# Local attention with eight straight-line bodies in place of a register loop, and four buffers for the expert rows in place of two

## The edit

The loop over a register is replaced on every engine by eight bodies with n as a constant. The expert rows get four buffers, chunk n in buffer n mod 4, each with a semaphore of its own, and the load of chunk n waits for the combine of chunk n - 4. SLOTS is 4.

```diff
--- before.py
+++ after.py
@@ -810,8 +810,7 @@
 
         s_dve = sem("s_dve")
         s_pool = sem("s_pool")
-        s_loaded = sem("s_loaded")
-        s_loaded_second = sem("s_loaded_second")
+        loaded = [sem(f"loaded{k}") for k in range(SLOTS)]
         edges = sem("edges")
         combined = Signal(sem("combined"), 1)
         stats_ready = Signal(sem("stats_ready"), 1)
@@ -844,10 +843,7 @@
 
         def steps(eng, body):
 
-            body(0)
-            with eng.Fori(1, BATCH - AHEAD) as n:
-                body(n)
-            for n in range(BATCH - AHEAD, BATCH):
+            for n in range(BATCH):
                 body(n)
 
         def has(n, ahead):
@@ -858,13 +854,10 @@
 
         @block.sync
         def _(sp):
-            routed_rows.load(sp, 0, s_loaded)
-            routed_rows.load(sp, 1, s_loaded_second, 1)
-            sp.wait_ge(combined.sem, combined.at(0, 1))
-            routed_rows.load(sp, 2, s_loaded)
-            with sp.Fori(3, BATCH) as n:
-                sp.wait_ge(combined.sem, combined.at(n - 1, 1))
-                routed_rows.load(sp, n, s_loaded)
+            for n in range(BATCH):
+                if n >= SLOTS:
+                    sp.wait_ge(combined.sem, combined.at(n - SLOTS, 1))
+                routed_rows.load(sp, n, loaded[n % SLOTS], n % SLOTS)
 
         @block.gpsimd
         def _(pool):
@@ -995,11 +988,7 @@
 
             def take_stats(n):
 
-                if isinstance(n, int) and n == 1:
-                    routed_rows.combine(dve, own, n, s_loaded_second, 1, combined, slot=1)
-                else:
-                    routed_rows.combine(dve, own, n, s_loaded, 1 if isinstance(n, int) and n == 0 else n, combined)
-
+                routed_rows.combine(dve, own, n, loaded[n % SLOTS], n // SLOTS + 1, combined, slot=n % SLOTS)
                 if isinstance(n, int) and n in (1, 2):
                     dve.wait_ge(scales_ready.sem, scales_ready.at(n - 1, 1))
                 for t in range(T):
@@ -1498,7 +1487,7 @@
             experts(nc, 0, BATCH - 1, everything, sems, preparation)
         kT = sb("kT", [P, SEQ + WIN - 1])
         vT = sb("vT", [P, BATCH * VW])
-        rows = sb("rows", [P, 2, TOPK, T, D])
+        rows = sb("rows", [P, SLOTS, TOPK, T, D])
         routed_rows = RoutedRows(X, yt_d, gate, mhalf, eps, rows)
         everything = locals()
         window_attention(nc, X, routed_rows, everything)
```

## The program it belongs to

```python
x = x + gated_attention(layernorm(x))
x = x + ffn(layernorm(x))
x = x + window_attention(layernorm(x))     # the change acts here
x = x + ffn(layernorm(x))

def window_attention(h):                   # 16 heads of 8, window of 7 tokens
    q, k, v = h @ w_q + b_q, h @ w_k + b_k, h @ w_v + b_v
    # for each token: the keys and values of the 7 tokens around it
    scores = einsum('bhsd,bhskd->bhsk', q, k_win) / sqrt(8)
    attn = softmax(where(valid, scores, -inf))
    return einsum('bhsk,bhskd->bhsd', attn, v_win) @ w_o + b_o

def ffn(h):                                # 8 experts, each token goes to 2
    base = silu(h @ base_w1) @ base_w2
    top_w, top_i = top_k(softmax(h @ router_w), 2)
    return base + sum over the two of top_w * (silu(h @ exp_w1[e]) @ exp_w2[e])
```

## Where the time went without the edit

| | before |
|---|---|
| median of 3 runs | 882.76 us (882.75 to 883.5) |
| the profiled execution's own time | 884.05 us |
| its span | 882.3 us |
| PE, PEld busy | 662.5, 489.3 us |
| DVE, ACT, POOL busy | 563.5, 441.7, 440.0 us |
| mean granted TensorE clock | 0.885 of full speed |
| window attention stage | about 405 to 598 us of the span |

### Its profile

One profiled execution on the slowest core, in us unless ns is written; L12 is line 12 of the kernel. 1 busy time (PEld: TensorE's weight loads), 2 busy tenths in 40 slices (PEclk: granted clock), 3 DMA queues, 4 the chain that ended last, 5 costly groups with the idle time before them and its releaser, 6 DMA issues. The chain is left out here.

```text
span 882.3 us, 17396 instructions
## 1 busy us (share of the span) xinstructions
PE 662.5 (75%) x5854; PEld 489.3 (55%) x5854; DVE 563.5 (64%) x1222; ACT 441.7 (50%) x605; POOL 440.0 (50%) x548
## 2 busy tenths in 40 slices
PE   2978998874779999960799888882369149999910
PEld 1433544443778999950355555552359149999910
DVE  4777777773776666643488888754676126766616
ACT  1544667653656777741422222105658127777704
POOL 5942436666372666661333333324577725666620
PEclk9998999996989999985889999986579669999965
DMA  7900000011032333312000000000031122333219
GB/s 207 275 2 0 1 1 25 25 34 40 25 98 67 90 92 92 90 50 71 25 24 25 24 24 0 1 1 0 22 101 53 51 67 59 95 89 94 73 39 268
DMA packets 69213, 53.29 MB, mean 60 GB/s; under 512 B 8656, under 2 KB 62672, under 8 KB 68880
## 3 DMA queue, kind: packets, MB, share of 16 engines
q1 hardware_dynamic: 54064, 29.95, 13.3%
q0 software_dynamic: 9088, 18.70, 6.3%
q10 hardware_dynamic: 5984, 3.61, 1.4%
HBM read 29.47 MB, written 24.87 MB: 62 GB/s over the span
## 5 line engine op out<-in xcount | busy, mean ns | idle before, releaser
L1669 POOL DMA_INDIRECT yt<-ffn_ys,ffn_xg x156 | 149.3, 957 | 116.3 <-DVE ffn_ys L1810 91.3
L1680 ACT ACTIVATE ffn_psH<-ffn_psH,scal 128x1024 f32<-128x1024 f32 x110 | 119.6, 1088 | 124.1 <-PE ffn_psH L1864 65.6
L1878 PE MATMUL ffn_psY<-W,ffn_hh 128*128 (+1 forms) x1760 | 167.7, 220 | 1.8 <-DVE ffn_hl L1796 1.8
L1796 DVE SCALAR_TENSOR_TENSOR ffn_hl<-ffn_psH,scal,ffn_hh 128x1024 f16<-128x1024 f32 x110 | 141.1, 1283 | 33.1 <-ACT ffn_hh L1686 27.4
L1878 PE MATMUL ffn_psY<-W,ffn_hl 128*128 (+1 forms) x880 | 159.8, 220 | 0.0
L184 POOL DMA_INDIRECT xg<-xs,slots x128 | 126.1, 985 | 66.4 <-issue 32.8
L1878 PEld LDWEIGHTS ffn_psY<-W,ffn_hh 128*128 128x128 f16 x1760 | 145.4, 98 | 7.4 <-issue 2.0
L1686 ACT ACTIVATE ffn_hh<-ffn_psH,scal 128x1024 f16<-128x1024 f32 x110 | 122.5, 1113 | 3.6
L1860 PE MATMUL ffn_psH<-ffn_xT,W 128*128 128x256 f16 x936 | 115.2, 273 | 0.3
L1860 PEld LDWEIGHTS ffn_psH<-ffn_xT,W 128*128 x936 | 85.7, 98 | 11.8 <-issue 1.1
L1878 PEld LDWEIGHTS ffn_psY<-W,ffn_hl 128*128 128x128 f16 x880 | 86.5, 98 | 0.0
(11 more groups left out here) (226 smaller groups left out, 1099.2 us busy)
## 6 DMA issues: line engine op xcount, KB each, us to landing
ffn_xg<-xg SPq DMA_DIRECT2D x78, 129.0 KB
staged_w<-in_exp_w SPq DMA_DIRECT2D x16, 256.0 KB, 5.1
rows<-yt SPq DMA_DIRECT2D x16, 256.0 KB, 3.1
fin_rows<-yt SPq DMA_DIRECT2D x16, 256.0 KB, 5.3
yt<-ffn_ys,ffn_xg POOLq DMA_INDIRECT x156
xg<-filler SPq DMA_DIRECT2D x16, 129.0 KB
X<-in_x SPq DMA_DIRECT2D x8, 256.0 KB, 4.8
xg<-xs,slots POOLq DMA_INDIRECT x128, 2.3
```

The lines of the kernel that those rows point to most:

```text
L1669: pool.indirect_dma_start(out=yt_d, out_offset=bass.IndirectOffsetOnAxis(ap=xg[:, k % LOADS, t, 2 * D:].bitcast(u32), axis=0), in_=ys[:, k ...
L1680: act.activation(psH[i % 2][:], psH[i % 2][:], ACT.Silu, scale=scal[:, 3:4]).then_inc(silued, 1)
L1796: dve.scalar_tensor_tensor(hl[:, i % RING], psH[i % 2][:], scal[:, 4:5], hh[:, i % RING], ALU.mult, ALU.subtract).then_inc(low, 1)
L1878: last = pe.matmul(psY[i % 2][:, t * D:(t + 1) * D], h[:, i % RING, rows], w, start=(c == 0 and k == 0), stop=(c == FC - 1 and k == 2))
```

## Forecast, written ahead of the run

The prediction took a ring of short hand-overs between engines to bound the local attention stage, with no engine full. Register savings in four looped bodies, 0.52 + 0.52 + 0.50 + 0.43 = 2.0 us, took 882.8 to 880.8 us, range 878.8 to 883.0.

## On the chip

Run time stayed within half a per cent, down by 0.41%.

The changed kernel takes 879.61 us (median; 878.78 to 881.2) against 883.2 us for the kernel before (882.75 to 885.3): a ratio of 0.9959, 95% interval 0.9948 to 0.997, so 3.6 us less, with 2.6 to 4.6 in the interval. The profiled execution took 879.14 us with a span of 877.4, where the one before took 884.05 with 882.3.

A forecast was written before the change was run, and what follows sets the result against it.

The forecast's parts named there:

- No engine is full, and the hand-overs set the pace: Local attention body, about 20.8 us: TensorE matmuls busy 18.6, VectorE 18.2; short hand-overs between PE, ACT, DVE and POOL set the pace.
- Where the price lies: Looped local attention bodies: half a microsecond each, read as the registers' computed addresses and waits and the return to the loop's start.
- the ring: Local attention stage: the closed chain of short hand-overs between PE, ACT, DVE and POOL, claimed to pace a body of about 20.8 us.
- VectorE's longer idle time at the boundary: Between bodies, waiting for the first bank of probabilities: 0.83 us after body 0, 1.03 after a loop body, showing the register price.
- the sum 0.52 + 0.52 + 0.50 + 0.43: Four looped local attention bodies, each brought to body 0's 20.29 us: 2.0 us saved, all on the path.
- The row buffers buy nothing: Expert row loads: extra buffers gain nothing, since the only wait for rows is 18.10 us before the first combine, the first load.
- Some tenths were allowed for the first load: Start of the row loads: loads 2 and 3, right behind 0 and 1, may delay the first by some tenths of a microsecond.
- The other side: Extra code fetched, crowded first loads or another expert-stage clock pattern cost 4 us and more, giving 885; chance of slower 0.07.

## Afterwards

### Why the prediction was right in its direction and low in its size

**The main cause.** The gain comes from taking the register loop out of the stage. The first five of its eight bodies (0, straight-line already, and 1 to 4, the loop) took 103.41 us in the kernel before and take 100.94 with straight-line code, 2.47 us less; with straight-line bodies and the old two buffers the whole kernel took 879.65 us, the same as the changed kernel's 879.61, against 883.2 before. The 2.47 us are 0.62 us for each of the four bodies that were looped, and they are shown; the rest of the 3.6 us goes with the loops too, but is not placed (below).

**No engine is full, and the hand-overs set the pace: right.** The prediction said that neither TensorE (18.6 us of matmuls in a body of 20.8) nor VectorE (18.2) bounds the body. With the register loop kept on VectorE alone a looped body took 20.53 us, with it kept on the three other engines 20.46, with it nowhere 20.19 and everywhere 20.81. Each part costs, and the two sums over the five bodies, 1.37 and 1.10 us, add up to the 2.47. The Trainium skill, page "Perfetto Trace Analysis", section "Identifying the Most-Contended Engine", looks for the bottleneck by occupancy, and does not take TensorE's matmul time for it but, among others, its weight loads. By these a looped body's fullest engine is VectorE (18.2 us of 20.8, against 10.9 of weight loads). The runs agree in part: the loop on VectorE alone lengthened the body by 0.34 us, but the loop on the three others, with none on VectorE, lengthened it by 0.27 too.

**Where the price lies: half right.** It was read as computed addresses, computed waits and the way back to the loop's start. The traces show three places on the ring: 0.17 us from POOL's last scale (shift) to ACT's normalise (the gap between the two bars went from 0.20 to 0.03 us), 0.11 from TensorE's first projection to ACT's copy of the values out of its bank (1.17 against 1.06 us), and 0.34 on VectorE between its first instruction and its statistics. Together 0.62 us a body. Both of ACT's places are instructions with a computed address, and none of the price on the ring stands at TensorE's way back to the loop's start. Where ACT has only a computed wait, there is no delay (0.69 against 0.70 us from TensorE's turn of xn to the copy of it). ACT's first instruction of a looped body, with constant addresses, starts 0.09 us late (0.73 against 0.64 us after the turn of the probabilities), and the body doesn't get longer by it: TensorE comes to its next hand-over to VectorE 2.55 us after that turn either way. VectorE's longer idle time at the boundary (1.03 against 0.83 us), which the prediction showed for it, is a mark of the three other engines' work, not of its own: it was 0.73 with VectorE alone looped, and 1.05 with the others looped. VectorE's own 0.34 us was not split between addresses and waits, and the loop was not run on ACT, POOL or TensorE alone.

**The size, the step that missed.** The forecast was 2.0 us, as the sum 0.52 + 0.52 + 0.50 + 0.43 over the four looped bodies, from the length of body 0 (20.29 us) as the model of a straight-line body. That body was not free of the loop: the copy of the probabilities that ends it is ACT's first instruction in the loop, and came 0.10 us late. With only VectorE looped body 0 took 20.19 us, with the other three looped 20.29. So each of the four terms was 0.10 too small, and a fifth of 0.10, body 0 itself, was left out: 0.10 + 0.62 + 0.62 + 0.61 + 0.52 = 2.47. The 0.10 is no price of its own: it is what body 4, the last of the loop, is short of, since the copy that ends it is straight-line again, and the whole is four times 0.62. The remaining 1.1 us of the measured 3.6 had no term in the sum at all. That 879.61 us lies as near to the forecast 880.8 as it does owes something to the start: the sum began at 882.8 us, the median of three runs, and eight gave 883.2.

**What is left open.** The time fell by 3.6 us (2.6 to 4.6), and the bodies show 2.47, just below that interval. About a microsecond is not placed. It isn't in the row buffers (879.65 us without them), and bodies 5 to 7 gave none of it (47.21 us before, 47.58 after). The two profiled executions differ by 1.42 us ahead of the stage's first combine and by 1.40 behind the stage, in code that is the same. But in six traces of six kernels the first combine began anywhere from 405.92 to 409.42 us, the earliest in a kernel with all its loops, and the part behind the stage took from 282.31 to 284.36 us. The two longest of these are the two kernels looped on every engine (283.71 and 284.36, the others up to 282.79), which two traces can't tell from chance. The medians show a pattern. Less its five bodies, the kernel before takes 779.8 us (883.21 - 103.41) and the same with a wide tile of rows 779.2 (882.59 - 103.43); those are the two with the loop on every engine. The changed kernel takes 778.7, straight-line bodies with two buffers 778.7, the loop on VectorE alone 778.7, and the loop on the three others 778.2. So against the changed kernel the two with some loops show no rest, and against the kernel before they show it again, 1.15 and 1.58 us by the medians and about 2 by the ratios of 0.9964. As far as medians of 8 to 27 runs tell, the rest goes with the loop on all of the engines, outside the five bodies. Where it lies, ahead of the stage, behind it or in the clock's spells, was not settled.

**The row buffers buy nothing: right, and no cost shows either.** Some tenths were allowed for the first load, crowded by those behind it. From the first issue to the first combine the kernel takes 3.66 us before, 3.74 after, and 3.73 with two buffers and straight-line code. The 18 us wait for the first load is the same, 18.10 us before and 18.17 after. The loads waited for nothing that mattered before: each had a body's time, 20 us, and landed some 3 us after its issue.

**The other side.** More code to fetch, or a worse pattern of the clock behind the stage, was to cost 4 us and more. It didn't come. The page counts 0.85 MB of instruction transfers after the change and 0.82 before. The first five bodies ran at the granted clock of 1.00 before and after (2.4 GHz), and bodies 5 to 7 with a mean of 0.93 in both. The clock's spells at 1.2 GHz did move: in the changed kernel the mean was 0.85 in body 7 (0.73 before) and 0.93 in body 6 (1.00 before), and the one was 1.3 us shorter, the other 1.6 longer.

### What to carry to other kernels

A register loop in a tightly handed-over pipeline costs little each time, here 0.62 us of 20.8, and the parts add up: 0.34 us from the loop on VectorE and 0.28 from the loop on the three others, which shows at the starts of two instructions of ACT. So read the ring from start to start, in one body of each kind, and price every gap on it; a delay that another engine has waiting time for, as the 0.09 us of ACT's copy here, doesn't count. Don't take the body next to a loop as the model of a straight-line one, since its last hand-over may already stand in the loop (here 0.10 us): take it from a kernel with no loop, or add a bound for it. Buffers are worth adding only where a wait names the load that they would bring forward; here the only such wait was the first load.

### What the runs showed of the hardware that was not expected

- On ACT the price of a computed address lies between the instructions' bars: the same bars (0.23 us for POOL's shift, 1.65 for ACT's four normalisations) stand 0.20 us apart with a computed address of X, and 0.03 with a constant one. A computed wait value alone shows no such gap: the copy of the turned xn starts 0.69 us after the turn with it, and 0.70 without.
- The straight-line body repeats to 0.01 us five times over (20.18 or 20.19), while the same code ahead of it reaches the stage anywhere within 3.5 us (405.92 to 409.42) in six traces. A difference of 2 us is read from the bodies with certainty, and from one execution's span not at all.
- VectorE's first three products of a body (two inputs in SBUF, 128x512 fp32) take 3.60 us in body 2 after the change, where POOL's last product and its addition of the bias overlap the first two: 1.32, 1.75 and 0.68 us. In body 5, where POOL's were done before, the three take 1.89 us. The Trainium skill, page "SBUF — State Buffer", section "SBUF: two separate sides", has a VectorE instruction with two SBUF inputs and a GpSimd (POOL) instruction that reads SBUF lock one pair of ports against each other, and the trace agrees: the two that overlap took about twice as long and more, the third its 0.68 us.
